# Two heads' values in one product: unpadded value pairs and a pick by columns in the two self attentions of a Perceiver kernel

**Profiler page.** How to read it: one execution, slowest core, us unless ns; L and a number is a source line. 1 busy time by engine, 2 the same in 40 slices (tenths; PEclk the granted TensorE clock), 3 DMA queues, 4 the chain that set the end, 5 groups by cost and what they waited for, 6 DMA issues and landing times. The chain is left out here.

```text
span 2532.3 us, 63976 instructions
## 1 busy us (share of the span) xinstructions
PE 2396.0 (95%) x24375; PEld 1871.1 (74%) x24394; DVE 1717.8 (68%) x4016; ACT 1254.4 (50%) x2934; POOL 1475.8 (58%) x1656
## 2 busy tenths in 40 slices
PE   7999999999999999999777999699999999999998
PEld 3557787878787888887455578588888888887566
DVE  6887868686868686865576844466556656644886
ACT  4656656565656565655342323254454445444333
POOL 6867757676767676765673245575466446322455
PEclk9999999999999999999898999799999999999999
DMA  5341211111111111110103359452234234210001
GB/s 195 142 146 42 64 36 47 36 47 36 46 37 44 39 41 41 42 37 15 31 4 115 129 183 306 155 159 83 68 100 99 68 79 100 63 53 30 3 4 36
DMA packets 225072, 190.01 MB, mean 75 GB/s; under 512 B 89473, under 2 KB 212930, under 8 KB 224770
## 3 DMA queue, kind: packets, MB, share of 16 engines
q1 hardware_dynamic: 211330, 154.45, 20.6%
q0 software_dynamic: 9216, 27.28, 4.6%
q10 hardware_dynamic: 4224, 4.20, 0.5%
HBM read 151.53 MB, written 34.31 MB: 73 GB/s over the span
## 5 line engine op out<-in xcount | busy, mean ns | idle before, releaser
L295 POOL TENSOR_TENSOR rk<-ss,neg_half 128x32 f32<-128x32 f32 x64 | 348.0, 5437 | 247.6 <-DVE ss L277 247.6
L1887 PE MATMUL banks<-rowsT,qk 128*128 128x257 f32 x1024 | 245.3, 382 | 0.6 <-ACT qk L1812 0.6
L328 ACT ACTIVATE ksq<-kT 128x512 f32<-128x512 f32 x256 | 161.1, 629 | 161.2 <-DVE kT L271 161.1
L271 DVE COPY kT<-banks 128x512 f32<-128x512 f32 x256 | 177.0, 692 | 61.0 <-PE banks L382 56.3
L382 PE MATMUL banks<-x_hi,wk_hi 128*128 128x256 f32 x1024 | 213.2, 289 | 1.1 <-DVE kT L271 1.0
L1887 PEld LDWEIGHTS banks<-rowsT,qk 128*128 128x128 f32 x1024 | 190.9, 192 | 27.7 <-ACT qk L1812 0.8
L382 PE MATMUL banks<-x_hi,wk_lo 128*128 128x256 f32 x1024 | 206.4, 283 | 0.0
L382 PE MATMUL banks<-x_lo,wk_hi 128*128 128x256 f32 x1024 | 205.3, 282 | 0.1
L1275 ACT ACTIVATE score<-score,ntop 128x289 f32<-128x289 f32 x256 | 135.4, 530 | 113.1 <-DVE ntop L1139 112.9
L1700 POOL DMA_INDIRECT parts<-scratch_expert,address x128 | 134.2, 1049 | 90.8 <-DVE residual L1593 45.6
L1730 POOL CAST r_hi<-diff 128x512 fp32r<-128x512 f32 x64 | 41.4, 647 | 236.7 <-PE banks L1913 233.8
(11 more groups left out here) (377 smaller groups left out, 6464.1 us busy)
## 6 DMA issues: line engine op xcount, KB each, us to landing
rowsT<-in_ctxT SPq DMA_DIRECT2D x64, 257.0 KB
wgu<-in_expert_gu SPq DMA_DIRECT2D x64, 256.0 KB, 3.8
rows<-in_ctx SPq DMA_DIRECT2D x64, 256.0 KB
raw<-in_ctx SPq DMA_DIRECT2D x61, 256.0 KB
scratch_qT<-qT SPq DMA_DIRECT2D x16, 512.0 KB, 2.6
scratch_kT<-kT SPq DMA_DIRECT2D x16, 512.0 KB, 3.1
q<-scratch_qT SPq DMA_DIRECT2D x64, 128.0 KB
kT<-scratch_kT SPq DMA_DIRECT2D x64, 128.0 KB
```

The source lines that it names most:

```text
L271: nc.vector.tensor_copy(m.kT[:, k, 2 * i:2 * i + 2, 0:ROWS], banks[i % 2].rearrange("p (a r) -> p a r", a=2)).then_inc(s.kT, 1)
L295: nc.gpsimd.tensor_tensor(m.rk[:], m.ss[:], kit.neg_half[:, 0:KF * H], ALU.pow).then_inc(s.rk, 1)
L328: nc.scalar.activation(m.ksq[:, 2 * i:2 * i + 2, :], m.kT[:, k, 2 * i:2 * i + 2, 0:ROWS], ACT.Square).then_inc(s.ksq, 1)
L1887: mm = nc.tensor.matmul(score[h][:, c - h * HALF, 0:CTX], m.qk[:, f, j, c * BT:(c + 1) * BT, :].rearrange("p h q -> p (h q)"), m.rowsT[:, ...
```

**Starting point.**

| | before |
|---|---|
| time, median of 3 (lowest to highest) | 2532.25 us (2527.24 to 2532.91) |
| span of the profiled execution | 2532.3 us |
| PE busy | 2396.0 us (95%), 24375 instructions |
| weight loads (PEld) | 1871.1 us (74%), 24394 |
| DVE (VectorE) | 1717.8 us (68%), 4016 |
| ACT (ScalarE) | 1254.4 us (50%), 2934 |
| POOL (GpSimd) | 1475.8 us (58%), 1656 |
| mix products of both self attentions (L2597) | 4096 matmul records, 1240.8 to 2517.2 us |

**Task.**

```python
q = rms_norm(proj(Wq), qn_w)          # B, 16 heads, 32 tokens, 16 channels
k = rms_norm(proj(Wk), kn_w)
v = proj(Wv)
scores = einsum('bhnd,bhmd->bhnm', q, k) * scale
attn = softmax(scores, axis=-1)
out = einsum('bhnm,bhmd->bhnd', attn, v)
out = out.transpose(0, 2, 1, 3).reshape(B, N, D)
return out @ Wo.T
```

**Patch.** The values of a pair of heads stay side by side in 32 columns, without zeros, and are the stationary operand of one product with the weights of both heads (64 columns). Each result part then has 32 rows (two heads' channels) by 64 columns (two heads' queries), of which the rows of the even head are wanted from the first 32 columns and those of the odd head from the last 32. ScalarE copies the first halves, scaled by a column `own[:, 0]` of ones and zeros by row; VectorE then adds the second halves times `own[:, 1]` in two instructions, one for each half of the channels, placed in its step after `queries_keys_T` (`mix_T`). The wait of the scores on `s.yT` is now for these additions. The heads' order in the score banks changes so that a pair lies side by side, the zero fill on GpSimd goes, and the copy of the values becomes one instruction instead of two.

```diff
--- before.py
+++ after.py
@@ -2193,7 +2193,7 @@
 
     with kit.stage() as st:
         m = kit.buffers(
-            st, xl=([P, 2, D], F32), xlT=([P, 2, FC, P], F32), qk=([P, 2, WIDTH], F32), v=([P, VB, H, S], F32), qkT=([P, 2, WIDTH], F32), qT=([P, 2, H * S], F32),
+            st, xl=([P, 2, D], F32), xlT=([P, 2, FC, P], F32), qk=([P, 2, WIDTH], F32), v=([P, VB, H // 2, S], F32), own=([P, 2], F32), qkT=([P, 2, WIDTH], F32), qT=([P, 2, H * S], F32),
             score=([P, H, S], F32), top=([P, H], F32), prob=([P, H, S], F32), mass=([P, H], F32), rmass=([P, H], F32), pT=([P, 2, H, S], F32), yT=([P, FC, P], F32))
         if rotary:
             r = kit.buffers(st, one=([P, P], BF16), causal=([P, HC, S], BF16),
@@ -2202,18 +2202,18 @@
         else:
             r = kit.buffers(st, raw=([P, 2, 512], F32), sq=([P, 512], F32), ss=([P, 2 * H], F32), rss=([P, 2, 2 * H], F32), gain=([P, 2], F32))
             w = wm.w
-        s = kit.sems(stage, "zero one masked gain qb xl xlT_ps xlT qk_ps v_ps sq raw v ss scaled rss lat cosed turned qk qkT qrT_ps qT s_ps "
-                     "top shift p mass rmass prob pT y_ps yT o_ps biased x_add passed")
+        s = kit.sems(stage, "own one masked gain qb xl xlT_ps xlT qk_ps v_ps sq raw v ss scaled rss lat cosed turned qk qkT qrT_ps qT s_ps "
+                     "top shift p mass rmass prob pT y_ps even yT o_ps biased x_add passed")
 
 
 
         score = kit.all[:, 4:8, 0:P].rearrange("p a (c k) -> p a c k", c=HC)
         value_bank = kit.psum(1)[:, D:2 * D] if rotary else kit.psum(3)[:, 0:D]
-        mixed = kit.all[:, 4:8, P:P + FC * S].rearrange("p b (f q) -> p b f q", f=FC)
+        mixed = kit.all[:, 4:8, P:P + FC * 2 * S].rearrange("p b (f c) -> p b f c", f=FC)
 
         def place(h):
 
-            return h % BT * HC + h // BT
+            return h // 2 % BT * HC + h // 8 * 2 + h % 2
 
         def past(engine, sem, value):
 
@@ -2298,6 +2298,12 @@
 
                     past(dve, s.y_ps, n - 1)
                     nc.vector.transpose(m.pT[:, n % 2].rearrange("p h q -> p (h q)"), m.prob[:].rearrange("p h k -> p (h k)")).then_inc(s.pT, 1)
+
+                def mix_T(n):
+                    dve.wait_ge(s.even, n + 1)
+                    for f in range(FC):
+                        yT = m.yT[:, f].rearrange("p (b q) -> p b q", b=BT)
+                        nc.vector.scalar_tensor_tensor(yT, mixed[:, :, f, S:2 * S], m.own[:, 1:2], yT, ALU.mult, ALU.add).then_inc(s.yT, 1)
 
                 def add(n):
                     dve.wait_ge(s.o_ps, n + 1)
@@ -2328,6 +2334,8 @@
                     if has(3):
                         queries_keys(n + 3)
                         queries_keys_T(n + 3)
+                    if has(0):
+                        mix_T(n)
                     if has(4):
                         if rotary:
                             cosines(n + 4)
@@ -2339,6 +2347,7 @@
                             norm.tile(dve, t)
 
                 def constants():
+                    nc.vector.tensor_reduce(m.own[:], kit.ident[:].rearrange("p (a i e) -> p i a e", i=2, e=EV), AX.XY, ALU.add).then_inc(s.own, 1)
                     dve.wait_ge(weights.loaded, weights.count)
                     if rotary:
                         nc.vector.tensor_scalar(r.qb[:], wm.wqkb[:], LS, None, ALU.mult).then_inc(s.qb, 1)
@@ -2395,10 +2404,6 @@
                 if rotary:
                     nc.gpsimd.memset(r.one[:], 1.0).then_inc(s.one, 1)
                     pool.wait_ge(weights.loaded, weights.count)
-
-                pool.wait_ge(s.xl, 2)
-                nc.gpsimd.memset(m.v[:, 0], 0.0).then_inc(s.zero, 1)
-                nc.gpsimd.memset(m.v[:, 1:VB], 0.0).then_inc(s.zero, 1)
                 steps(step)
                 if last is not None:
                     last.total(pool, 3)
@@ -2433,14 +2438,9 @@
 
                 def values(n):
                     act.wait_ge(s.v_ps, n + 1)
-                    if n < 2:
-                        act.wait_ge(s.zero, n + 1)
 
                     past(act, s.y_ps, n - VB + 1)
-                    src = value_bank.rearrange("p (a i e) -> p a i e", i=2, e=EV)
-                    dst = m.v[:, n % VB].rearrange("p (a i) l -> p a i l", i=2)
-                    for i in range(2):
-                        nc.scalar.copy(dst[:, :, i, i * EV:(i + 1) * EV], src[:, :, i, :]).then_inc(s.v, 1)
+                    nc.scalar.copy(m.v[:, n % VB].rearrange("p a l -> p (a l)"), value_bank).then_inc(s.v, 1)
 
                 def queries(n):
                     if n == 0:
@@ -2464,7 +2464,9 @@
                     act.wait_ge(s.y_ps, n + 1)
 
                     past(act, s.o_ps, n)
-                    nc.scalar.copy(m.yT[:].rearrange("p f (b q) -> p b f q", b=BT), mixed).then_inc(s.yT, 1)
+                    if n == 0:
+                        act.wait_ge(s.own, 1)
+                    nc.scalar.activation(m.yT[:].rearrange("p f (b q) -> p b f q", b=BT), mixed[:, :, :, 0:S], ACT.Identity, scale=m.own[:, 0:1]).then_inc(s.even, 1)
 
                 def step(n, has):
                     if not rotary and has(2):
@@ -2528,7 +2530,7 @@
 
                     if rotary:
                         past(pe, s.x_add, n - 4)
-                    past(pe, s.v, n * 2)
+                    past(pe, s.v, n)
                     product(value_bank, n, slice(QK, QK + D), rotary).then_inc(s.v_ps, 1)
 
                 def project(n):
@@ -2569,7 +2571,7 @@
                     pe.wait_ge(s.qkT, n + 1)
                     past(pe, s.shift, n)
 
-                    past(pe, s.yT, n - 1)
+                    past(pe, s.yT, (n - 1) * FC)
                     if rotary:
                         if n == 0:
                             pe.wait_ge(s.masked, 1)
@@ -2579,7 +2581,7 @@
                         for i in range(BT):
                             for b in range(BT):
                                 a, tokens = (i + b) % BT, slice(b * S, (b + 1) * S)
-                                h = c * BT + a
+                                h = c // 2 * 2 * BT + 2 * a + c % 2
                                 mm = nc.tensor.matmul(score[tokens, a, c, :], m.qT[tokens, n % 2, query(h)], m.qkT[tokens, n % 2, key(h)],
                                                       start=not rotary, stop=True, skip_group_check=True)
                     mm.then_inc(s.s_ps, 1)
@@ -2590,19 +2592,18 @@
                     if more:
                         pe.wait_ge(s.shift, n + 2)
                     for f in range(FC):
-                        for i in range(2):
-                            for a in range(BT):
-                                for b in range(BT):
-                                    rows, part, h = slice(b * S, (b + 1) * S), slice(a * S, (a + 1) * S), f * 2 * BT + 2 * a + i
-                                    mm = nc.tensor.matmul(mixed[part, b, f, :], m.v[rows, n % VB, h, :], m.pT[rows, n % 2, place(h), :],
-                                                          start=(i == 0), stop=(i == 1), skip_group_check=True)
+                        for a in range(BT):
+                            for b in range(BT):
+                                rows, part, pair = slice(b * S, (b + 1) * S), slice(a * S, (a + 1) * S), f * BT + a
+                                mm = nc.tensor.matmul(mixed[part, b, f, :], m.v[rows, n % VB, pair, :], m.pT[rows, n % 2, place(2 * pair):place(2 * pair + 1) + 1, :],
+                                                      start=True, stop=True, skip_group_check=True)
                     mm.then_inc(s.y_ps, 1)
 
                 def output(n):
-                    pe.wait_ge(s.yT, n + 1)
+                    pe.wait_ge(s.yT, (n + 1) * FC)
 
                     if rotary:
-                        pe.wait_ge(s.v, min(n + 5, NT) * 2)
+                        pe.wait_ge(s.v, min(n + 5, NT))
                     past(pe, s.x_add, n)
                     for f in range(FC):
                         mm = nc.tensor.matmul(kit.psum(1)[:, 0:D], m.yT[:, f, :], wm.wo[:, f, :], start=(f == 0), stop=(f == FC - 1))
```

**Forecast.** TensorE was taken to pace the rotary self attention, VectorE's step order with GpSimd's inverse roots the plain one; plain 10 - 3 + 4 and rotary 2 - 3 + 3 summed to +13 us: 2545 us, range 2533 to 2557.

**Outcome.** Run time went up by 1.6%.

| | before | after |
|---|---|---|
| time, median of 5 (lowest to highest) | 2530.32 us (2527.24 to 2532.91) | 2573.5 us (2563.62 to 2581.31) |
| span of the profiled execution | 2532.3 us | 2566.1 us |
| PE busy, matmul records | 2396.0 us, 24375 | 2402.1 us, 22346 |
| weight loads, busy and records | 1871.1 us, 24394 | 1865.7 us, 22346 |
| DVE busy | 1717.8 us | 1730.2 us |

The changed kernel takes 1.0158 times as long, 95% interval 1.014 to 1.0175: some 43 us slower, with a twelfth fewer records on TensorE.

What follows compares the result with a forecast made beforehand.

Steps and rivals of the forecast that it cites:

- The main cause: Both self attentions: scores wait for yT, delivered by VectorE only after qkT, so they cannot run beside VectorE's transposes.
- +0.9 us per full step: Plain self attention: the next top comes about 0.6 + 1.35 us after qkT instead of 0.49, less 0.52 idle.
- the forecast had 11: Plain self attention as a whole: 10 us over eleven full steps, less 3 covered by stalls, plus 4 in the last steps.
- 10 - 3 = 7: Plain self attention, eleven full steps: 10 us of added time, of which 3 us are covered by stalls already there.
- 4 was forecast: Plain self attention, last steps without a new tile's queries: about 4 us added.
- 3 us off for stalls relieved: Rotary self attention: about 3 us saved because existing stalls are relieved.
- The delay of the scores: Rotary self attention: additions of 0.6 us delay the scores by only 0.1 to 0.2 us per step, +2 us in all.
- the forecast had +2: Rotary self attention as a whole: +2 us for delayed scores, less 3 for stalls relieved, plus 3 in its last steps.
- 3 was forecast: Rotary self attention, last steps: 3 us added.
- The way to the faster side: Rotary stage: TensorE's saving of 8.5 + 5.8 us counts in full, small plain-stage loss, 2522 us; chance of faster 0.07.

**Why the prediction was right about the side and wrong about the size.**

The forecast was 2545 us, 2533 to 2557, slower; the changed kernel took 2573.5 us against 2530.3 us, outside the range, with a loss three times the +13 us forecast.

**The main cause was named rightly and is shown.** VectorE, not ScalarE, now delivers the mixed rows, and it does so only after it has transposed the next queries and keys; the scores wait for that, and VectorE's next softmax waits for the scores, so the two engines take turns. With that wait alone added to the kernel before, and none of the change's work, the kernel took 2570.1 us against 2531.3 us. With the same additions placed right behind the softmax, the changed kernel took 2527.6 us: the place of the additions in VectorE's order is worth 46 us (2573.5 - 2527.6).

**The step in the plain self attention was undersized: the sum put the clock at nothing.** The forecast gave +0.9 us per full step, from the gap between VectorE's transpose of queries and keys and its next top (the row maximum that starts the softmax), less 0.52 us of idle time that would go. These terms held: the gap was 0.49 us, was forecast at 1.95 us and is 2.07 us, and the 0.52 us went. Yet from top to top a step took 9.91 us (1294.23 to 1304.14) against 7.92 us (1281.92 to 1289.84), +2.0 us. What the sum left out is the output product, which stands behind the scores in TensorE's order. As TensorE came to idle for VectorE, its granted clock in this stage fell from 0.91 to 0.76. In this step the output product took 1.91 us at 1.2 GHz where it takes 1.03 us at 2.4 GHz, and VectorE's residual addition waited 0.91 us for it: the gap's growth of 1.58 us (2.07 - 0.49), less 0.52 us, plus 0.91 us make 1.97 us. With four products per step added to the changed kernel in TensorE's idle gap, a step without a stall ran at 2.4 GHz throughout, had no such wait and took 8.80 us: +0.9 us, as forecast. So some 1.1 us of the step's +2.0 us go with the clock. One step of the changed kernel itself, with a clock of 0.96, took 9.03 us.

**The plain stage as a whole lost 25.4 us, the forecast had 11.** By ScalarE's sixteen copies of the mixed rows (yT), the first step lost 4.0 us (13.1 instead of 9.1 us; nothing was forecast for it), the next eleven 13.5 us (106.7 instead of 93.2 us; 10 - 3 = 7 was forecast), and the last three 7.8 us (27.3 instead of 19.5 us; 4 was forecast). The eleven lost less than eleven times 2.0 us, because the kernel before had stalls there as well (three of its steps took 9.6 to 10.1 us from top to top) and because some steps after ran at a higher clock; so taking something off for stalls was right in its sign. In the last steps TensorE ran at 1.2 GHz (granted clock 0.50 from 1370 to 1390 us), and one stall of 2.3 us fell into the scores.

**The stalls in the rotary self attention were given the wrong sign.** The forecast took 3 us off for stalls relieved. Before, TensorE's stalls without a visible releaser lay mostly in the mix, four of 1.5 to 1.9 us. After the change six of 1.4 to 2.0 us, 10.6 us in sum, lie in the scores, the output product and the rows' transpose, all ahead of VectorE on the new chain. VectorE's wait for the projections behind the mix did fall, from 9.5 to 0.8 us, but its wait for scores rose from 0.9 to 17.4 us and that for the output product from 2.3 to 8.7 us. The delay of the scores was also undersized: in the step that ends at 2431.68 they begin 0.95 us behind the transpose, where they began 0.50 us behind it before, so 0.45 us later instead of 0.1 to 0.2, as the products of the causal mask, which stand ahead of the scores, wait for the additions too (TensorE idled for them in ten places of the stage, 8.9 us). The stage lost 14.0 us where the forecast had +2: 11.6 us before its last three steps, and 2.3 us in these, where 3 was forecast. Fewer instructions did not end the stalls; where they come from was not tried.

**The gain on TensorE was there, and the additions took it back.** The way to the faster side named in the forecast put it at 8.5 + 5.8 us in the rotary stage. With the additions left out the kernel took 2501.6 us (0.9886 of the kernel before, 0.986 to 0.9912), with 15.0 us less in the rotary stage and 9.6 us less in the plain one. Adding the odd heads' halves early costs about 26 us of that (2501.6 to 2527.6), adding them late 72 us (2501.6 to 2573.5).

**Open:** how much of the plain stage's whole loss is the clock. The four added products per step raised its mean to 0.89 but came with 8.9 us of stalls in the scores (2.3 us without them), and the kernel still took 2567.3 us. Open too is what causes the stalls.

**What to carry to other kernels.**

When a result moves from one engine to another, do not price only its instructions: look at where the new producer's fixed order puts them, and who waits for that result. If the producer itself waits for that consumer, the two engines start to take turns, and everything that stands on the consumer ahead of the answer (stalls, a lower clock, the next product in line) counts in full from then on. The remedy can be one line: the same two additions a few instructions earlier turned a loss of 43 us into a gain of about 4 us (0.9982 of the kernel before, 0.9969 to 0.9995).

**What the runs showed of the hardware.**

- Mix products on 32 x 32 parts of the array with twice the columns are not twice as long: at 2.4 GHz the 128 records of 32 columns took 1.28 us in a step of the plain stage before, 64 records of 64 columns took 0.84 us in a step with the additions placed early.
- In the plain stage after, TensorE idled 2.41 us ahead of the scores of one step (they begin at 1302.70), and the output product behind them ran at 1.2 GHz: 1.91 us instead of 1.03 us at 2.4 GHz. With four added products per step in that gap, three steps without a stall ran at 2.4 GHz throughout and took 8.8 us instead of 9.9.
- The mean granted clock of a stage does not order the kernels by time: in the plain stage 0.83 went with 128.5 us (additions early), 0.85 with 140.8 us (the wait alone), 0.89 with 145.0 us (added products).
- With a quarter fewer matmul records in the two stages (3884 to 2924 in the plain one) TensorE's longest stalls without a visible releaser in the rotary stage stayed near 2 us each (1.9 before, 2.0 after) and changed place, from the mix to the scores.
